# Attention stage of a four-layer graph network: written-out turns, transposes a round earlier, normalising on GpSimd

## The diff under test

`pipeline` now writes out all eight turns, in the attention stage and in the mixing stage. On TensorE and ScalarE the transpose of the normalised rows (HT) stays in its round, while QK, VAL and SCORE lie one round behind it, the exponential two, and PT and OUT1 three. GpSimd also makes the negated mean times the inverse deviation (`shift`) and normalises the rows, x times `rstd` plus `shift`. VectorE no longer normalises; it copies the values out of the matmul banks, which ScalarE did, and follows an order of its own, `ON_VECTOR`. Addresses of x in this stage are constants.

```diff
@@ -105,14 +105,6 @@
 
             for j in range(k, k + n):
                 nc.vector.bn_aggr(mv[:, j], stats[:, j]).then_inc(done, 1)
-
-        def norm_apply(b0, k, n, done, slot=0):
-
-            for j in range(k, k + n):
-                nc.vector.tensor_scalar(hn[:, slot + j], x[:, bass.ds(b0 + j, 1), :].rearrange("p a c -> p (a c)"),
-                                        mv[:, slot + j, 0:1], rstd[:, slot + j:slot + j + 1], ALU.subtract,
-                                        ALU.mult).then_inc(done, 1)
-
 
         GB = NB // 2
         A = [sync_names(nc, ctx, " ".join(f"{n}{g}" for n in
@@ -690,14 +682,15 @@
         nmax = tmp("nmax", [P, NB])
         rsum = tmp("rsum", [P, NB])
         rinv = tmp("rinv", [P, NB])
-        S = sync_names(nc, ctx, "b_stats b_aggr b_var b_rstd b_hn b_hTp b_hT b_qp b_q b_vp b_v b_sp b_s b_max b_e b_pTp "
+        S = sync_names(nc, ctx, "b_stats b_aggr b_var b_nmean b_rstd b_shift b_hn b_hTp b_hT b_qp b_q b_vp b_v b_sp b_s b_max b_e b_pTp "
                                 "b_pT b_op b_inv b_o")
         HT, PT, QK, VAL, SCORE, OUT1, EXP, STATS, APPLY = range(9)
 
 
-        BESIDE = [(HT, 0), (PT, 2), (QK, 0), (VAL, 0), (EXP, 1), (SCORE, 0), (STATS, 0), (OUT1, 2), (APPLY, 1)]
-
-        def pipeline(engine, stage, beside):
+        IN_ROUND = [(HT, 0), (PT, 3), (QK, 1), (VAL, 1), (EXP, 2), (SCORE, 1), (STATS, 0), (OUT1, 3), (APPLY, 1)]
+        ON_VECTOR = [(OUT1, 4), (STATS, 0), (VAL, 1), (SCORE, 1)]
+
+        def pipeline(stage, beside):
 
             def turn(i, first, last):
                 for step in range(W1):
@@ -706,12 +699,10 @@
                         if g >= 0:
                             stage(i, what, g, not last, not first)
                         elif not first:
-                            stage(i - 1, what, g + W1, True, True)
-
-            turn(0, True, False)
-            with engine.Fori(1, TURNS - 1) as i:
-                turn(i, False, False)
-            turn(TURNS - 1, False, True)
+                            stage(i - 1, what, g + W1, True, i > 1)
+
+            for i in range(TURNS):
+                turn(i, i == 0, i == TURNS - 1)
             for step in range(max(behind for _, behind in beside)):
                 for what, behind in beside:
                     if behind > step:
@@ -725,23 +716,31 @@
         def by4(ap, n=QB):
             return ap.rearrange("p (b t) -> p b t", b=n)
 
-        def group_rstd(pool, s, count, g):
-
-            r = rstd[:, g * QB:(g + 1) * QB]
-            wait_apart(pool, s["aggr"], count * QB + QB)
-            nc.gpsimd.tensor_scalar(r, mv[:, g * QB:(g + 1) * QB, 1], EPS, None, ALU.add).then_inc(s["var"], 1)
-            pool.wait_ge(s["var"], count + 1)
-            nc.gpsimd.tensor_tensor(r, r, half[:, 0:QB], ALU.pow).then_inc(s["rstd"], 1)
-
-        NORM = {n: S["b_" + n] for n in ("stats", "aggr", "var", "rstd")}
         with nc.Block() as block:
             @block.gpsimd
             def _(pool):
                 def stage(i, what, g, more, before):
+                    count = i * W1 + g + 1
+                    r, sh = rstd[:, g * QB:(g + 1) * QB], shift[:, g * QB:(g + 1) * QB]
                     if what == STATS:
-                        group_rstd(pool, NORM, i * W1 + g, g)
-
-                pipeline(pool, stage, BESIDE)
+                        pool.wait_ge(S["b_aggr"], count * QB)
+                        nc.gpsimd.tensor_scalar(r, mv[:, g * QB:(g + 1) * QB, 1], EPS, None, ALU.add).then_inc(
+                            S["b_var"], 1)
+                        nc.gpsimd.tensor_scalar(sh, mv[:, g * QB:(g + 1) * QB, 0], -1.0, None, ALU.mult).then_inc(
+                            S["b_nmean"], 1)
+                        pool.wait_ge(S["b_var"], count)
+                        nc.gpsimd.tensor_tensor(r, r, half[:, 0:QB], ALU.pow).then_inc(S["b_rstd"], 1)
+                        pool.wait_ge(S["b_nmean"], count)
+                        pool.wait_ge(S["b_rstd"], count)
+                        nc.gpsimd.tensor_tensor(sh, sh, r, ALU.mult).then_inc(S["b_shift"], 1)
+                    elif what == APPLY:
+                        pool.wait_ge(S["b_shift"], count)
+                        pool.wait_ge(S["b_hTp"], count)
+                        for j in range(g * QB, (g + 1) * QB):
+                            nc.gpsimd.tensor_scalar(hn[:, j], x[:, turn_start(i + 1) + j], rstd[:, j:j + 1],
+                                                    shift[:, j:j + 1], ALU.mult, ALU.add).then_inc(S["b_hn"], 1)
+
+                pipeline(stage, IN_ROUND)
 
             @block.vector
             def _(dve):
@@ -755,9 +754,15 @@
                         dve.wait_ge(S["b_s"], count)
                         nc.vector.tensor_reduce(nmax[:, g * QB:(g + 1) * QB], prob[:, g], AXX, ALU.max,
                                                 negate=True).then_inc(S["b_max"], 1)
+                    elif what == VAL:
+                        dve.wait_ge(S["b_vp"], count)
+                        nc.vector.tensor_copy(val[:, g], by4(bank(VAL, g))).then_inc(S["b_v"], 1)
                     elif what == STATS:
-                        norm_stats(turn_start(i + 1), g * QB, QB, S["b_stats"])
-                        wait_apart(dve, S["b_stats"], i * NB + (g + 1) * QB)
+                        for j in range(g * QB, (g + 1) * QB):
+                            nc.vector.bn_stats(stats[:, j], x[:, turn_start(i + 1) + j]).then_inc(S["b_stats"], 1)
+                        dve.wait_ge(S["b_stats"], count * QB)
+                        if i > 0:
+                            dve.wait_ge(S["b_shift"], count - W1)
                         norm_aggr(g * QB, QB, S["b_aggr"])
                     elif what == OUT1:
                         dve.wait_ge(S["b_e"], count)
@@ -766,17 +771,13 @@
                         dve.wait_ge(S["b_op"], count)
                         dve.wait_ge(S["b_inv"], count)
                         for b in range(QB):
-                            xs = x[:, bass.ds(i * NB + g * QB + b, 1), :].rearrange("p a c -> p (a c)")
+                            xs = x[:, i * NB + g * QB + b]
                             ins = nc.vector.scalar_tensor_tensor(xs, bank(OUT1, g)[:, b * C:(b + 1) * C],
                                                                  rinv[:, g * QB + b:g * QB + b + 1], xs,
                                                                  ALU.mult, ALU.add)
                         ins.then_inc(S["b_o"], 1)
-                    elif what == APPLY:
-                        dve.wait_ge(S["b_hTp"], count)
-                        dve.wait_ge(S["b_rstd"], count)
-                        norm_apply(turn_start(i + 1), g * QB, QB, S["b_hn"])
-
-                pipeline(dve, stage, BESIDE)
+
+                pipeline(stage, ON_VECTOR)
 
             @block.scalar
             def _(act):
@@ -790,8 +791,6 @@
                         copy(S["b_hTp"], count, hT1[:, g], bank(HT, g), S["b_hT"], ACT.Relu)
                     elif what == QK:
                         copy(S["b_qp"], count, hmT[:, g], bank(QK, g), S["b_q"])
-                    elif what == VAL:
-                        copy(S["b_vp"], count, val[:, g], bank(VAL, g), S["b_v"])
                     elif what == EXP:
                         act.wait_ge(S["b_max"], count)
                         for b in range(QB):
@@ -802,7 +801,7 @@
                     elif what == PT:
                         copy(S["b_pTp"], count, probT[:, g], bank(PT, g), S["b_pT"])
 
-                pipeline(act, stage, BESIDE)
+                pipeline(stage, IN_ROUND)
 
             @block.tensor
             def _(pe):
@@ -814,38 +813,44 @@
                 def stage(i, what, g, more, before):
                     count = i * W1 + g + 1
                     if what == HT:
-                        if before:
+                        if i > 0:
                             pe.wait_ge(S["b_hn"], (count - W1) * QB)
+                        if count > 1:
+                            pe.wait_ge(S["b_hT"], count - 1)
                         four(bank(HT, g), lambda dst, b: nc.tensor.transpose(dst, hn[:, g * QB + b], ident[:]),
                              S["b_hTp"])
                     elif what == QK:
                         pe.wait_ge(S["b_hT"], count)
+                        if count > 1:
+                            pe.wait_ge(S["b_q"], count - 1)
                         nc.tensor.matmul(bank(QK, g), m_qk[:], hT1[:, g].rearrange("p b t -> p (b t)"),
                                          start=True, stop=True).then_inc(S["b_qp"], 1)
                     elif what == VAL:
-                        if before or g > 0:
+                        if count > 1:
                             pe.wait_ge(S["b_v"], count - 1)
                         four(bank(VAL, g), lambda dst, b: nc.tensor.matmul(dst, hT1[:, g, b], w_vo[:],
                                                                            start=True, stop=True), S["b_vp"])
```

(16 more changed lines are left out.)

## The computation

```python
def reference(x, adj, ...):            # x: 128 x 128 x 128, adj: 128 x 128
    h = relu(layernorm(x)); x = x + L0(h)              # two graph convolutions, LSTMs over windows of 1 to 4
    h = relu(layernorm(x)); x = x + L1(h, adj, Wqkv, Wo)
    h = relu(layernorm(x)); x = x + L2(h, W, adj, bias)
    h = relu(layernorm(x)); x = x + L3(h, ...)         # attention over 256 edges, 4 heads
    return x

def L1(h, adj, Wqkv, Wo):
    q, k, v = split(h @ Wqkv, 3)
    scores = einsum('btd,bsd->bts', q, k) / sqrt(C) + adj
    scores = where(tril, scores, -1e30)
    return einsum('bts,bsd->btd', softmax(scores), v) @ Wo
```

## Where the time went without the edit

| | |
|---|---|
| profiled execution, its own time | 1332.07 us |
| its span in the trace | 1330.3 us |
| busy share of the span: TensorE (PE), VectorE (DVE), ScalarE (ACT), GpSimd (POOL) | 91%, 77%, 63%, 26% |
| first and last query-key matmul of the attention stage start at | 739.5 and 896.4 us |
| mixing stage, 960 to 1010 us: busy PE, DVE, ACT, POOL | 50.00, 38.93, 38.18, 34.76 us |
| granted TensorE clock, 906 to 912 us, 912 to 960 us and 960 to 1010 us | 0.52, 0.95, 1.00 |

### Its profile

How to read it: one execution, slowest core, us unless ns; L and a number is a source line. 1 busy time by engine, 2 the same in 40 slices (tenths; PEclk the granted TensorE clock), 3 DMA queues, 4 the chain that set the end, 5 groups by cost and what they waited for, 6 DMA issues and landing times. The chain is left out here.

```text
span 1330.3 us, 25504 instructions
## 1 busy us (share of the span) xinstructions
PE 1208.8 (91%) x7808; PEld 1028.3 (77%) x7808; DVE 1020.4 (77%) x2892; ACT 834.2 (63%) x1836; POOL 345.8 (26%) x587
## 2 busy tenths in 40 slices
PE   2899999999899999999989799997999899978998
PEld 1678788787787877878878678876777688856998
DVE  6677877878778777787787699997777578776776
ACT  3476575675757757757567577775777376752332
POOL 3110200201002001020020122224667488842332
PEclk7899999999999999999999999998999899988999
DMA  9300000000000000000000000000000000001222
GB/s 272 84 1 1 1 1 1 0 0 0 0 0 0 0 0 0 0 0 0 0 1 1 1 1 0 0 0 1 1 0 0 0 2 1 2 1 32 75 75 71
DMA packets 24707, 20.85 MB, mean 16 GB/s; under 512 B 1744, under 2 KB 20304, under 8 KB 24400
## 3 DMA queue, kind: packets, MB, share of 16 engines
q1 hardware_dynamic: 24656, 20.21, 5.3%
HBM read 11.82 MB, written 8.39 MB: 15 GB/s over the span
## 5 line engine op out<-in xcount | busy, mean ns | idle before, releaser
L565 ACT ACTIVATE gate<-ps,b_lstm 128x256 f32<-128x256 f32 (+2 forms) x624 | 300.2, 557 | 36.8 <-PE ps L592 36.8
L590 PE MATMUL ps<-H_hi,w_hi 128*128 128x256 f32 (+2 forms) x624 | 212.7, 342 | 42.1 <-ACT gate L565 25.2
L591 PE MATMUL ps<-H_hi,w_lo 128*128 128x256 f32 (+2 forms) x624 | 205.4, 330 | 0.0
L592 PE MATMUL ps<-H_lo,w_hi 128*128 128x256 f32 (+2 forms) x624 | 196.1, 335 | 6.6 <-DVE H_lo L534 5.3
L575 ACT ACTIVATE tanh_c<-cell 128x512 f32<-128x512 f32 (+2 forms) x176 | 90.4, 514 | 127.7 <-DVE cell L525 81.7
L590 PEld LDWEIGHTS ps<-H_hi,w_hi 128*128 128x128 f32 x624 | 117.6, 189 | 68.1 <-ACT gate L565 32.6
L134 POOL TENSOR_SCALAR rstd<-mv 128x8 f32<-128x8 f32 x18 | 12.5, 694 | 601.0 <-DVE mv L107 600.9
L592 PEld LDWEIGHTS ps<-H_lo,w_hi 128*128 128x128 f32 x624 | 114.8, 189 | 25.1 <-DVE H_lo L534 17.4
L591 PEld LDWEIGHTS ps<-H_hi,w_lo 128*128 128x128 f32 x624 | 118.0, 189 | 7.7
L590 PE MATMUL ps<-hid_hi,w_hi 128*128 128x256 f32 (+2 forms) x384 | 119.2, 317 | 0.8 <-DVE hid_hi L531 0.8
L591 PE MATMUL ps<-hid_hi,w_lo 128*128 128x256 f32 (+2 forms) x384 | 117.4, 312 | 0.0
(11 more groups left out here) (203 smaller groups left out, 3034.4 us busy)
## 6 DMA issues: line engine op xcount, KB each, us to landing
out<-x SPq DMA_DIRECT2D x32, 256.0 KB, 2.3
w_raw<-in_WihT SPq DMA_DIRECT2D x1, 1024.0 KB, 8.4
w_raw<-in_WhhT SPq DMA_DIRECT2D x1, 1024.0 KB, 8.4
wqkvT<-in_WqkvT SPq DMA_DIRECT2D x1, 192.0 KB, 5.2
w_sb<-in_W SPq DMA_DIRECT2D x1, 192.0 KB, 4.9
ends_row<-in_src_row SPq DMA_DIRECT2D x1, 128.0 KB, 3.6
ends_row<-in_dst_row SPq DMA_DIRECT2D x1, 128.0 KB, 4.3
x<-in_x_in SPq DMA_DIRECT2D x8, 0.5 KB, 10.4
```

The costliest lines, as they stand in the source:

```text
L565: nc.scalar.activation(gate[:, g, z, 0:w * GB], gate_bank(g, k, m)[:, 0:w * GB], ACT.Tanh if z == G else ACT.Sigmoid, bias=b_lstm[:, 4 * ( ...
L590: nc.tensor.matmul(dst, w_hi[:, src, p - 1, z], v_hi, start=start, stop=False)
L591: return nc.tensor.matmul(dst, w_lo[:, src, p - 1, z], v_hi, start=False, stop=False)
L592: return nc.tensor.matmul(dst, w_hi[:, src, p - 1, z], v_lo, start=False, stop=stop)
```

## On the chip

The kernel now needs 1.7% less time.

The changed kernel takes 1309.62 us (median of four runs, 1309.45 to 1312.74) against 1332.61 us (median of four, 1331.55 to 1334.45), a ratio of 0.983 with a 95% interval of 0.981 to 0.984. That is 23 us, where 9.5 us were forecast, and it lies under the lower end of the range, 1316 us. The profiled execution took 1309.45 us, its span is 1307.6 us.

A forecast was written before the change was run, and what follows sets the result against it. VectorE's work was taken to bound the attention round, falling to 4.7 us: 0.37 us saved over 31 rounds is 11.5 us, less about 2 us for the deeper pipeline, so 1332 - 9.5 gives 1322.5 us, between 1316 and 1330.

The forecast's parts named there:

- That VectorE has next to no slack, and that TensorE's wait must be hidden too: Attention round: VectorE busy 18.33 of 20 us; TensorE idles 0.40 us before the query-key product, which earlier transposes hide.
- VectorE's round becomes 1.31 + 1.31 + 1.44 + 0.65 = 4.7 us: Attention round: VectorE sheds 1.02 us of normalising, gains a 0.65 us copy; mask, statistics and reciprocal stay as they were.
- That TensorE, at about 4.6 us, does not hold the round: Attention round: without its 0.40 us wait TensorE's own work fits in about 4.6 us, so it sets no limit.
- 0.37 us a round: Attention stage: claimed saving in each round, 11.5 us over 31 rounds.
- The deeper pipeline gives about 2 us back: Attention stage's filling and last scores: an added step and one more round of statistics lose about 2 us.
- Writing the turns out in the mixing stage should change nothing: Mixing stage: no gain from writing out, since TensorE is busy throughout there.
- GpSimd at 0.4 to 0.5 us for each 128x128, about 3.7 us a round: Attention round: GpSimd goes from 1.26 us to about 3.7 us with its new operations, still under the round.
- The rival, 0.85 us each: Attention round: GpSimd normalises at 0.85 us per 128x128, its 5.3 us sets the pace, kernel about 1340 us; slower 0.10.

## Afterwards

### Why the prediction was wrong in size

**The main cause of the gain.** Several limits lay close together in the attention stage's round: VectorE's work, TensorE's wait for ScalarE's copy of the transposed rows, and behind them ScalarE's own sequence. The change lifts all of them at once, until only TensorE's work is left. The round went from 5.07 to 4.47 us, and 29 such rounds are 17.8 of the 22.7 us of span. The runs show each limit by itself:

| kernel | round, us | what held it | kernel, us |
|---|---|---|---|
| before | 5.07 | VectorE's work, in a hardware loop | 1332.6 |
| only written out | 4.99 | TensorE's wait for the copy of the transposed rows, 0.33 us, and for the exponentials, 0.17 us | 1329.8 |
| changed, transposes not ahead | 4.99 | TensorE's wait for the copy of the transposed rows, 0.49 us | 1326.0 |
| changed, VectorE normalises, ScalarE copies values | 4.83 | VectorE's work | 1325.0 |
| changed, ScalarE copies values | 4.63 | ScalarE's exponentials, for which TensorE waits 0.17 us | 1318.3 |
| changed | 4.47 | TensorE's work, no wait noted in front of it | 1309.6 |

Measured from the kernel that is only written out, the new division of the work brings 3.8 us and the lead of the transposes, their place a round ahead of their use, 4.8 us, each without the other; together they bring 20 us. In the changed kernel the profile notes no wait in front of a matmul, apart from the first rounds and the last. VectorE has little room there, but some: where it was behind, it did a whole round in 4.40 us (762.12 to 766.52 us of the trace). No run had the new division and the lead with the turns still looped. As an estimate, VectorE would then need its 4.40 us and the 0.24 us that register addresses and an extra semaphore increment cost it, 4.64 us, and would hold the round.

**That VectorE has next to no slack, and that TensorE's wait must be hidden too,** was right. Before, VectorE's maxima came every 5.07 us, while TensorE's query-key products came every 5.00 us on average, with their wait in it. With the transposes' lead taken back VectorE had 0.5 us less work than its round lasted, and the round stayed at 4.99 us.

**"VectorE's round becomes 1.31 + 1.31 + 1.44 + 0.65 = 4.7 us"** is the first step that failed, through the terms that were left as they were: VectorE needs 4.40 us and doesn't hold the round. The copy took 0.58 us there and 0.63 in the later rounds, near the 0.65 estimated. But reciprocal and addition fell from 1.44 to 1.31 us and the statistics from 1.31 to 1.20 us, though the operations on data are the same. They were read in a looped turn, where the addresses of x come out of registers, four small register operations of 69 ns in each group's addition, and where an extra semaphore increment stands behind the wait on the statistics. The trace of before had the first of these in it: in its last turn, which was always written out, reciprocal and addition took 1.29 us, while the statistics kept their increment and their 1.31 us. With writing out alone both shorter times appear, on an unchanged order of work. So these 0.24 us a round come from the constant addresses and plain waits, and they were only worth their time since the lead had also freed TensorE.

**That TensorE, at about 4.6 us, does not hold the round** failed as well. Its work is 4.47 us back to back, and it is TensorE that holds the changed round. The forecast's subtraction mixed two rounds: 5.08 less 0.40 is 4.68; the 4.6 come out only from TensorE's own 4.99 us, from one query-key product to the next:

```profile
826.31 0.30 PEld L823 LDWEIGHTS ps<-hT,m_qk 128*128 128x128 f32 x2 [0.40 <-ACT hT L785]
...
831.30 0.30 PEld L823 LDWEIGHTS ps<-hT,m_qk 128*128 128x128 f32 x2 [0.33 <-ACT hT L785]
```

Without the lead, the way from the transposes to the query-key product took 1.39 to 1.40 us in two kernels against 0.88 us in the changed one, so the wait cost 0.52 us, not the 0.40 us of the one idle note that was subtracted; a second gap, 0.17 us, stood in front of the transposition of the exponentials.

Together these two turned 0.37 us a round into 0.61: 17.8 us instead of 11.5. Of the 13.2 us that the span gained beyond the forecast, 6.3 lie here; filling and draining have 3.8, and the mixing stage 2.9.

**"The deeper pipeline gives about 2 us back"** was wrong in sign. Filling did take 3.1 us longer to the first maximum, TensorE running at a granted clock of 0.50 there from 738 to 742 us. But the next two rounds took 3.4 us less. Before, TensorE waited 2.26 us for the first exponentials, since ScalarE copied the values ahead of them, and then ran at a clock of 0.67 (750 to 754 us); with the copy moved it waited 1.36 us and kept 1.00. ScalarE's table load of 1.28 us stands in front of the exponentials in both. With the new division but the transposes not ahead, these two rounds took 9.35 us. The end of the stage took 1.5 us less, VectorE having no rows to normalise between its last additions. In all 1.8 us were gained, 3.8 us away from the forecast.

**"Writing the turns out in the mixing stage should change nothing"** held for most of that stage: 0.8 of its 2.9 us lie between its first and last addition. With its turns looped again that stretch took 130.4 us, and 129.8 before; five kernels with it written out took 128.1 to 129.1. The other 2.1 us came from its start, where TensorE ran at 1.2 GHz before and at 2.4 GHz after. Before, the clock had fallen at 906 to 907 us, behind waits of 1.48 and 0.69 us, and the pause of 2.8 us came only then. In the changed kernel the pause was 1.5 us and the clock stayed. Four more kernels with the stage written out started it in 11.4 to 12.4 us with half clock in it, against 9.9 us in the changed one. Two of these four, and the one with this stage looped again, came to the start behind the same 1.5 us pause at full clock, and it fell to half in the first 5 us. So what counts is whether the clock falls ahead of this start or in it. Why it held in the changed kernel stays open, and these 2.1 us of the gain are luck as far as the runs tell.

**GpSimd at 0.4 to 0.5 us for each 128x128, about 3.7 us a round,** was right: 0.45 us each, and 14.8 to 15.5 us busy in 20, which is at most 3.5 us a round. The rival, 0.85 us each, fell.

VectorE wasn't slowed by GpSimd's new work either. Its additions, which run inside GpSimd's normalising (826.26 to 827.39 us in 826.07 to 827.81), took 343 ns each, and 344 in this stage before. Its statistics, in part beside it, took 277 and 278 ns. GpSimd's 128 operations lie between 444 and 452 ns. The Trainium skill, in "SBUF — State Buffer", section "Who interferes with whom", says that a VectorE instruction with at most one input in SBUF and outside the two-port modes doesn't contend with GpSimd. The trace agrees: no VectorE operation of this round reads more than one whole tensor from SBUF, the addition one from PSUM, one from SBUF and a column of scalars.

The Trainium skill, in "Trainium Kernel Development and Optimization", section "Best Practices", advises to judge how near a kernel is to its roofline by the busy share of the weight loads and by MFU (the useful arithmetic as a share of the peak), not by the busy share of the matmuls. The trace agrees: matmul busy time in 20 us went only from 19.56 to 20.00 us, while weight loads went from 16.01 to 17.93, a factor of 1.12, where the round shrank by 1.13. With the value copy given back to ScalarE the matmuls were busy 20.00 us as well, in a round of 4.63 us, and the weight loads 16.91.

### What to carry to other kernels

Before pricing what an engine is relieved of, work out the round that each engine would need without its waits, and expect the largest of these. With such limits within half a microsecond of each other, a part of the change looks poor (0.2% for the writing out, 0.4 and 0.6% with the division or the lead added), and all of it together brought 1.7%. Where the kernel has both looped and written-out turns, read the same operation in both, since the difference is what the loop costs and goes away with it. Where two engines seem to hold a round together, look for rounds in which one is behind and catches up: they show how long it needs by itself.

### What the runs showed of the hardware

- Register addresses (0.13 us, at the addition) and an extra semaphore increment (0.11 us, between statistics and aggregation) cost VectorE 0.24 us in a round of 5.07, though the additions and statistics themselves took as long as before; the time stood in the gaps between the starts.
- GpSimd normalises 128x128 in float32 in 0.45 us, 0.43 from start to start (1.74 us for four); VectorE took 0.26 us from start to start (1.11 us for four), so GpSimd takes 1.7 times as long. For 128x512 with two inputs GpSimd took 1.29 us, and VectorE 0.69 us with one of the inputs in PSUM.
- The mixing stage's start, from its first transpose to its first addition, took 9.9 to 12.4 us in kernels whose operations there are the same: 9.9 where TensorE was granted 2.4 GHz all through, 11.4 to 12.4 in the six others, where it was at 1.2 GHz for some microseconds. In three of these six the longest wait of TensorE shortly before the fall was the 1.5 us between the stages, which the kernel with 9.9 us has too.
